# A transformer layer on one core: a new job table, bank use and prologue in the attention stage, and one exponential over two PSUM banks

## The diff under test

Both scores of a pair are now issued together, ahead of the products for the maxima, and one exponential of 1024 columns reads both banks; the next pair's scores wait for it. The `ring` halves serve the maxima only, and the transposes back of the output (`n`) go through `misc`, in round 5. Splitting the maxima moves from VectorE to GpSimd. The misc jobs follow two tables, `FIRST` and `STEADY`. In the prologue GpSimd no longer fills the Q and K buffers; SyncE writes the constant rows by DMA, ScalarE and TensorE no longer wait for the fills, the first two pairs of groups are turned first, and the second sequence's projections come later. VectorE takes the second sequence's statistics, after all of X has been loaded, ahead of its share of the rotation.

```diff
-    ROUNDS = [(G, r) for G in range(-4, NGT) for r in range(8) if (G, r) >= (-4, 6)]
-    TAIL = (NGT, 0)
+    ROUNDS = [(G, r) for G in range(-5, NGT) for r in range(8)]
+    TAIL = [(NGT, r) for r in range(4)]
...
-    A_LEAD = 7
-    A_TURN = [("xt", 0), ("xt", 1), ("qk", 0), ("qk", 1), ("qk", 2), ("qk", 3), ("v", 0), ("v", 1)]
...
+    FIRST = {(-5, 1): ("turn", 0, 0), (-5, 4): ("turn", 0, 1), (-5, 6): ("turn", 1, 0), (-4, 0): ("turn", 1, 1),
+             (-2, 2): ("xt", 1, 0), (-2, 4): ("xt", 1, 1), (-2, 6): ("qk", 1, 0), (-1, 0): ("qk", 1, 1),
+             (-1, 4): ("qk", 1, 2), (-1, 6): ("qk", 1, 3), (0, 5): ("turn", 2, 0), (0, 7): ("turn", 2, 1),
+             (1, 0): ("turn", 3, 0), (1, 2): ("turn", 3, 1), (0, 4): None, (0, 6): None, (1, 1): ("xt", 2, 0), (1, 4): ("xt", 2, 1),
+             (1, 6): ("qk", 2, 0), (2, 0): ("qk", 2, 1), (2, 2): ("qk", 2, 2), (2, 4): ("qk", 2, 3), (3, 1): None,
+             (3, 2): ("turn", 4, 0)}
+    STEADY = {(0, 0): ("turn", 1), (0, 1): ("v", 0), (0, 2): ("v", 1), (0, 4): ("xt", 0), (0, 6): ("xt", 1),
+              (1, 1): ("qk", 0), (1, 6): ("qk", 1), (2, 0): ("qk", 2), (2, 4): ("qk", 3),
+              (3, 1): ("turn", 0), (3, 4): ("turn", 0), (3, 6): ("turn", 1)}
 
     def misc_at(G, r):
 
         if r == 3:
             return ("m", G + 1, 0) if 0 <= G + 1 < NGT else None
-        if r in (6, 7):
-            return ("turn", turn_at(G), r - 6) if turn_at(G) is not None else None
-        if r in (1, 5):
-            what, n = A_TURN[(G + A_LEAD) % NG * 2 + r // 4]
...
+        if (G, r) in FIRST:
+            return FIRST[G, r]
+        if r == 5:
+            return ("n", G - 1, 0) if G > 0 else None
...
 (GpSimd)
-        for st in q_st + k_st:
-            last = nc.gpsimd.memset(st[:, :, :].bitcast(F32), 0.0)
-        last.then_inc(zero_done, 1)
-        pool.wait_ge(zero_done, 2)
-        for st in k_st:
-            for a in range(2):
-                last = nc.gpsimd.memset(st[64 * a + 32:64 * a + 64, :, :].bitcast(F32), 1.0)
-        last.then_inc(consts, 1)
...
+        def max_split(Gn):
...
+            nc.gpsimd.tensor_copy(part_r[:, :], maxima).then_inc(nm_hi, 1)
+            pool.wait_ge(nm_hi, Gn + 1)
+            nc.gpsimd.tensor_copy(parts[:, :, 0], part_r[:, :].bitcast(F32)).then_inc(nm_done, 1)
+            nc.gpsimd.tensor_tensor(parts[:, :, 1], maxima, part_r[:, :].bitcast(F32), ALU.subtract).then_inc(nm_done, 1)
...
 (ScalarE)
-                for a in range(2):
-                    act.wait_ge(sc_ps, R * 2 + a + 1)
-                    nc.scalar.activation(probs[r // 2 % 2][r % 2][:, a, :], score[:, a, :], ACT.Exp,
-                                         scale=HD ** -0.5).then_inc(exp_done, 1)
+                act.wait_ge(sc_ps, R + 1)
+                nc.scalar.activation(probs[r // 2 % 2][r % 2][:, :, :], score[:, :, :], ACT.Exp,
+                                     scale=HD ** -0.5).then_inc(exp_done, 1)
...
 (TensorE)
-        def scores(G, p, kt, a):
+        def scores(G, p, kt):
             R = G * 8 + kt * 2 + p
-            if kt == 0 and a == 0:
+            if kt == 0:
                 pe.wait_ge(max_placed[G % 2], 64 * (G // 2 + 1))
             if R > 0:
-                pe.wait_ge(exp_done, R * 2 - 1 + a)
+                pe.wait_ge(exp_done, R)
             q, k = operands(G, p)
-            rows = slice(64 * a, 64 * a + 64)
-            nc.tensor.matmul(score[:, a, :], k[rows, kt * P:(kt + 1) * P], q[rows, :], start=True, stop=True).then_inc(sc_ps, 1)
+            for a in range(2):
+                rows = slice(64 * a, 64 * a + 64)
+                last = nc.tensor.matmul(score[:, a, :], k[rows, kt * P:(kt + 1) * P], q[rows, :], start=True, stop=True)
+            last.then_inc(sc_ps, 1)
...
-        for G, r in ROUNDS + [TAIL]:
+        for G, r in ROUNDS:
             if 0 <= G < NGT:
-                scores(G, r % 2, r // 2, 0)
+                scores(G, r % 2, r // 2)
             if natural_at(G, r):
                 natural_scores(*natural_at(G, r))
-            if 0 <= G < NGT:
-                scores(G, r % 2, r // 2, 1)
-            if normalised_at(G, r) is not None:
-                turn_back(normalised_at(G, r))
             if av_at(G, r):
                 attend(*av_at(G, r))
             if misc_at(G, r):
                 misc_job(misc_at(G, r))
```

More of the change, by code:

```diff
@@ L45, in attention @@
     halves = sb("halves", [P, QT])
+    one_rows = sb("one_rows", [HD, N])
+    zero_rows = sb("zero_rows", [HD, N])
     zero = sb("zero", [P, D])
@@ L66, in attention @@
     turned = nc.dram_tensor("turned", (2, 2, 2, P, N), F32, kind="Internal").ap()
-    negmax = [sb(f"negmax{i}", [P, 2, QT, 2]) for i in range(2)]
-    parts = sb("parts", [P, QT, 2, 2, 2])
-    part_r = sb("part_r", [P, QT, 2, 2], F32R)
+    negmax = [sb(f"negmax{i}", [P, QT, GH]) for i in range(2)]
+    parts = sb("parts", [P, QT * GH, 2])
+    part_r = sb("part_r", [P, QT * GH], F32R)
     max_rows = sb("max_rows", [2 * GH, N], F32R)
@@ L81, in attention @@
         sem(x) for x in "zero_done filled x_first x_rest w_loaded tables".split())
-    w_hi_done, w_split, consts, ones_v, stats_done, aggr_done = (
-        sem(x) for x in "w_hi_done w_split consts ones_v stats_done aggr_done".split())
+    w_hi_done, w_split, consts, rows_set, ones_v, stats_done, aggr_done = (
+        sem(x) for x in "w_hi_done w_split consts rows_set ones_v stats_done aggr_done".split())
     var_done, rstd_done, xn_done, xt_ps, xth_done, xtl_done = (
@@ L114, in av_at @@
         return (Ga, kt) if 0 <= Ga < NGT else None
-    def normalised_at(G, r):
-        return G - 1 if r == 3 and G > 0 else None
     A_JOBS = [("xt", 0), ("xt", 1), ("qk", 0), ("qk", 1), ("qk", 2), ("v", 0), ("qk", 3), ("v", 1)]
-    A_LEAD = 7
-    A_TURN = [("xt", 0), ("xt", 1), ("qk", 0), ("qk", 1), ("qk", 2), ("qk", 3), ("v", 0), ("v", 1)]
-    def turn_at(G):
-        J = G // 2 + 2
-        return J if G % 2 == 0 and J < NGT // 2 else None
+    FIRST = {(-5, 1): ("turn", 0, 0), (-5, 4): ("turn", 0, 1), (-5, 6): ("turn", 1, 0), (-4, 0): ("turn", 1, 1),
[4 rows of a table added]
+             (3, 2): ("turn", 4, 0)}
+    STEADY = {(0, 0): ("turn", 1), (0, 1): ("v", 0), (0, 2): ("v", 1), (0, 4): ("xt", 0), (0, 6): ("xt", 1),
+              (1, 1): ("qk", 0), (1, 6): ("qk", 1), (2, 0): ("qk", 2), (2, 4): ("qk", 3),
+              (3, 1): ("turn", 0), (3, 4): ("turn", 0), (3, 6): ("turn", 1)}
     def misc_at(G, r):
@@ L131, in misc_at @@
             return ("m", G + 1, 0) if 0 <= G + 1 < NGT else None
-        if r in (6, 7):
-            return ("turn", turn_at(G), r - 6) if turn_at(G) is not None else None
-        if r in (1, 5):
-            what, n = A_TURN[(G + A_LEAD) % NG * 2 + r // 4]
[L136 to L140, removed]
-    MISC_BEFORE = {now[2]: before[2] for before, now in zip(MISC, MISC[1:])}
[L142 to L145, removed]
-        if normalised_at(G, r) is not None:
-            RING.append(("n", normalised_at(G, r)))
-    RING_AT = {use: i for i, use in enumerate(RING)}
+        if (G, r) in FIRST:
+            return FIRST[G, r]
+        if r == 5:
+            return ("n", G - 1, 0) if G > 0 else None
+        if (G % NG, r) not in STEADY:
+            return None
+        what, n = STEADY[G % NG, r]
+        if what == "turn":
+            b = (G + 5) // NG
+            return (what, 2 * b + n, int((G % NG, r) in ((0, 0), (3, 4)))) if 2 <= b < B else None
+        b = {"v": G + 4, "xt": G + 8, "qk": G // NG * NG + 8}[what] // NG
+        return (what, b, n) if (1 if what == "v" else 2) <= b < B else None
+    MISC = [(G, r, misc_at(G, r)) for G, r in ROUNDS if misc_at(G, r)] + [(NGT, 1, ("n", NGT - 1, 0))]
+    MISC_BEFORE = {now[2]: before[2] for before, now in zip(MISC, MISC[1:])}
     def number(Gn, p, t):
@@ L171, in norm_at @@
     def norm_at(G):
-        b = (G + A_LEAD + 1) // NG
-        return b if (G + A_LEAD + 1) % NG == 0 and 2 <= b < B else None
+        b = (G + 9) // NG
+        return 2 if G == 0 else b if G % NG == 3 and 3 <= b < B else None
     def sync_engine(sp):
@@ L193, in place @@
             if J >= 3:
-                sp.wait_ge(sc_ps, (J - 3) * 32 + 32)
+                sp.wait_ge(sc_ps, (J - 3) * 16 + 16)
             st = (q_st, k_st)[kind][J % 3]
@@ L209, in sync_engine @@
         sp.wait_ge(consts, 1)
[L210 to L215, removed]
+        for i in range(3):
+            for st, rows in ((q_st, zero_rows), (k_st, one_rows)):
+                for a in range(2):
+                    sp.dma_start(st[i][64 * a + 48:64 * a + 64, :, :].bitcast(F32),
+                                 rows[:, :].unsqueeze(1).broadcast_to([HD, 4, N])).then_inc(rows_set, 16)
+        sp.wait_ge(rows_set, 16 * 12)
+        for J in range(2):
+            for kind in range(2):
+                store(J, kind)
+                place(J, kind)
+        for G in range(-1, NGT):
+            J = G // 2 + 2
+            if G == 0:
+                store(2, 0)
+            if G == 1:
```

(115 more changed lines are left out.)

## The computation

```python
q, k, v = jnp.split(layernorm(x) @ w_qkv, 3, axis=-1)     # (8, 512, 256) each
q, k, v = (heads(q), heads(k), heads(v))                  # 16 heads of 16
q = q * cos + rotate_half(q) * sin
k = k * cos + rotate_half(k) * sin
dots = jnp.einsum('bhid,bhjd->bhij', q, k) * hd ** -0.5
attn = jax.nn.softmax(dots, axis=-1)
out = jnp.einsum('bhij,bhjd->bhid', attn, v)
x = x + layernorm(out @ w_out + b_out)
# then x = x + layernorm(top-2 of 16 experts + shared expert)
```

## Where the time went without the edit

| | |
|---|---|
| median of three runs | 1129.36 us |
| the profiled execution | 1126.05 us |
| its span | 1124.3 us |
| busy: PE / DVE / ACT / POOL | 76% / 64% / 54% / 32% |
| 300 to 400 us, busy: PE / DVE / ACT / POOL | 91.34 / 81.48 / 70.53 / 24.72 us |
| 300 to 400 us, granted TensorE clock | 1.00 |
| 50 to 75 us, busy PE; clock | 12.07 of 25 us; 0.50 |

### Its profile

The page is one execution under the profiler, slowest core; times in us unless marked ns, Lnnn a source line. Parts: engine busy times, 40 slices in busy tenths (PEclk is TensorE's granted clock), DMA queues, the critical chain, the costliest instruction groups (busy, mean ns, idle before and its releaser), DMA issues. The chain is left out here.

```text
span 1124.3 us, 16982 instructions
## 1 busy us (share of the span) xinstructions
PE 857.2 (76%) x4978; PEld 538.3 (48%) x4979; DVE 718.8 (64%) x1530; ACT 603.7 (54%) x1271; POOL 358.4 (32%) x345
## 2 busy tenths in 40 slices
PE   0567999999999999998874777339926999968762
PEld 0433444343444444343324666238715788857651
DVE  3547888787878878778814788563303666626766
ACT  1214777677766777677763665323303777733432
POOL 9332140504123140500001444226770111144763
PEclk9858999999999999999996877659967999979885
DMA  5053545545454554434102111002221555431433
GB/s 182 28 122 61 125 119 133 120 112 120 116 123 94 122 125 95 94 86 93 16 1 72 52 52 52 3 29 85 87 100 57 165 175 164 149 94 52 124 106 112
DMA packets 68706, 107.22 MB, mean 95 GB/s; under 512 B 9634, under 2 KB 38818, under 8 KB 68642
## 3 DMA queue, kind: packets, MB, share of 16 engines
q1 hardware_dynamic: 59618, 79.15, 28.7%
q0 software_dynamic: 9024, 27.27, 7.3%
HBM read 55.53 MB, written 50.33 MB: 94 GB/s over the span
## 5 line engine op out<-in xcount | busy, mean ns | idle before, releaser
L372 DVE TENSOR_REDUCE negmax<-ring 128x2 f32<-128x1024 f32 x256 | 310.3, 1221 | 88.6 <-PE ring L528 86.9
L327 ACT ACTIVATE probs<-score 128x512 f32<-128x512 f32 x512 | 282.2, 599 | 93.5 <-PE score L540 91.5
L540 PE MATMUL score<-q_st,k_st 64*128 64x512 f32 x512 | 203.8, 460 | 18.6 <-ACT probs L327 18.3
L528 PE MATMUL ring<-k_st,q_st 48*128 48x512 f32 x512 | 175.2, 464 | 10.7 <-DMA k_st<-turned 4.5
L540 PEld LDWEIGHTS score<-q_st,k_st 64*128 64x128 f32 x512 | 82.6, 186 | 160.3 <-ACT probs L327 92.2
L550 PE MATMUL av<-probs,v_aug 128*32 128x512 f32 x1024 | 137.2, 608 | 2.1 <-ACT probs L327 1.2
L157 POOL TENSOR_TENSOR scratch<-qk_raw,cos 128x512 f32<-128x512 f32 x30 | 38.4, 1279 | 263.9 <-ACT qk_raw L284 262.7
L1215 POOL DMA_INDIRECT rows_in<-O,slots_i x64 | 64.4, 1006 | 58.7 <-DVE slots_i L1201 31.8
L528 PEld LDWEIGHTS ring<-k_st,q_st 48*128 48x128 f32 x512 | 68.1, 190 | 25.4 <-DVE negmax L372 13.6
L1401 POOL DMA_INDIRECT e_picked<-rows_out,slots_i x64 | 64.7, 1011 | 24.0 <-issue 17.6
L1308 DVE TENSOR_TENSOR m_xlo<-m_bx,m_xhi 128x256 fp32r<-128x256 f32 x80 | 34.0, 425 | 52.0 <-ACT m_xhi L1289 52.0
(11 more groups left out here) (211 smaller groups left out, 2003.4 us busy)
## 6 DMA issues: line engine op xcount, KB each, us to landing
q_st<-turned SPq DMA_DIRECT2D x96, 128.0 KB, 4.1
k_st<-turned SPq DMA_DIRECT2D x96, 128.0 KB, 4.1
rows_in<-zero SPq DMA_DIRECT2D x20, 512.0 KB, 4.0
m_rows<-rows_in SPq DMA_DIRECT2D x40, 256.0 KB, 2.7
rows_out<-m_y POOLq DMA_DIRECT2D x20, 512.0 KB, 3.4
X<-in_x SPq DMA_DIRECT2D x8, 512.0 KB, 7.1
turned<-turned_hiq SPq DMA_DIRECT2D x16, 256.0 KB, 2.0
turned<-turned_loq SPq DMA_DIRECT2D x16, 256.0 KB, 2.0
```

Source lines behind the costliest of these rows:

```text
L327: nc.scalar.activation(probs[r // 2 % 2][r % 2][:, a, :], score[:, a, :], ACT.Exp, scale=HD ** -0.5).then_inc(exp_done, 1)
L372: nc.vector.tensor_reduce(negmax[Gn % 2][:, p, t, :], ring[RING_AT["nat", (Gn, p, t)] % 2][:, :, :], AX.X, ALU.max, negate=True).then_inc( ...
L528: last = nc.tensor.matmul(half[:, a, :], q[rows, t * P:(t + 1) * P], k[rows, :], start=True, stop=True)
L540: nc.tensor.matmul(score[:, a, :], k[rows, kt * P:(kt + 1) * P], q[rows, :], start=True, stop=True).then_inc(sc_ps, 1)
```

## On the chip

Run time went up by 3.4%.

The changed kernel took 1166.91 us (median; 1160.44 to 1179.76) beside 1128.74 us of the kernel before: ratio 1.0344, 95% interval 1.0309 to 1.0378, so 3.4% slower. Its profiled span is 1161.6 us. The ratios leave out two runs that fell into a slower state of the chip, one of the changed kernel and one of experiment 5, and the medians do not, so a ratio is not quite the quotient of two medians.

The account below looks back on a forecast made before the run. No engine was taken as full, in-order TensorE as nearest; a serial score-exponential loop was the strongest new cost. 1129 + 30 for the rounds - 16 for the earlier start gave about 1143 us, range 1106 to 1172.

Parts of the forecast that it names:

- The serial loop: Score pair to whole exponential to next pair: 0.59 + 1.04 + about 0.07 = 1.70 us at least, also in light rounds.
- VectorE's splitting of the maxima: Work that VectorE loses in the change; claimed to be hardly on the path, with no size given.
- The earlier start: Prologue without GpSimd's fills: first exponential, at 92.46 us before, expected 12 to 20 us earlier; 16 in the sum.
- The fills: GpSimd's fills in the prologue of the kernel before, ending at 26.18 us, said to hold up the first transposes.
- the term for the rounds: Extra time over all 256 rounds from waiting for the whole exponential and from jobs: 25 to 40 us, taken as 30.
- 16 heavy rounds at 1.8 us: Of 32 rounds, those with attention's product: 0.73 us for scores and maxima's products plus 1.06 for attention's.
- 16 light ones at 1.7: Of 32 rounds, those with little work, held at the loop's least time of 1.70 us.
- 9.5 us of jobs: Projections and transposes per 32 rounds, many hung on heavy rounds by the new table, adding in full there.
- 1 to 3 us of stalls: Waits for the one shared bank, added per 32 rounds to 65.5 us, against 63.4 before.
- The way to the other side: Jobs fill the loop's gaps, score pairs overlap better, rounds stay 1.98 us, earlier start kept: 1110 us; over 1% faster 0.27.

Follow-up runs that it names:

- experiment 5: The kernel before, one exponential per bank, with projections and transposes of X moved from rounds 1 and 5 to rounds 2 and 4: 1143.06 us, ratio 1.0232.

## Review

### Why the prediction was right in direction and too small in size

The forecast was 1143 us, 14 us slower; the kernel took 1166.9, 38 us slower than the 1128.7 beside it.

**The main cause.** Both scores of a pair wait for the whole exponential of the pair before, so no round is shorter than 1.68 us (0.60 from score to exponential, 1.02 for it, 0.06 to the next score). Rounds with little work, which took about 1.25 to 1.35 us with one exponential per bank, no longer make up time, while the new job table puts jobs into rounds that are already full. Three jobs of every four groups stand in round 6, behind attention's product, where TensorE also waits about 0.95 us until VectorE's normalisation leaves the bank that it now shares. Each half of this was undone alone: the changed kernel with one exponential per bank took 1130.8 us, and with the pair's exponential kept and those three jobs moved to the light round 7 it took 1130.0, against 1128 to 1130 of the kernel before in those comparisons. With the old table the kernel with the pair's exponential took 1129.4 us: there 4 of 32 rounds had lain well below the floor, with the new table 12. The changed kernel with two exponentials that the next pair waits for together stayed 4.6% above the kernel before, so the wait is what costs and not the length of the instruction.

**The serial loop was forecast at 1.70 us, with an exponential of 1.04 us.** Right: 1.68 and 1.025 us. VectorE's splitting of the maxima was put as hardly on the path; with it on GpSimd VectorE waits more for the products of the maxima (106.8 us of 400, 62.7 before), but no run moved it alone.

**The earlier start was forecast at 12 to 20 us.** Right: the first exponential starts at 77.52 us in place of 92.46. The fills held up the start as forecast, as far as the trace tells: ScalarE's first copy of a transposed X starts at 13.73 us in place of 30.14.

**The step that failed is the size of the term for the rounds: put at 25 to 40 us and taken as 30, it measured 51.3.** Of these, 32.5 us go when the changed kernel has one exponential per bank again, and 18.8 stay. The size went wrong in three places.

- Jobs on heavy rounds. For four groups, 32 rounds, which took 63.4 us before, the forecast had 16 heavy rounds at 1.8 us, 16 light ones at 1.7, 9.5 us of jobs, for which it gave no row, and 1 to 3 us of stalls: 66.5 to 68.5 us. Measured at full clock: 69.5. Attention's rounds without a job took 1.68 us, not 1.8: the forecast had added 0.73 and 1.06 us, but each product starts a little before the one ahead of it has ended, and such a round took 1.66 us before as well. The jobs therefore cost more than was thought, 69.5 - 32 x 1.68 = 15.7 us above the floor in place of 10.5 to 12.5 with the stalls. The three rounds 6 with a job hold 5.8 of these (3.27, 4.27 and 3.26 us), about 2.9 of it the waits for the normalisation.
- The clock. Groups 4 to 23 took 71.8 us for four on average, 2.3 more than the two quickest of their five sets of four, which ran at full clock throughout; the forecast had no term for stretches at 1.2 GHz. Over five sets this is about 11.5 us, and 0.3 us of it is left in the run with three jobs moved.
- Where the estimate applies. Its 3.1 to 5.1 us for four groups were extended over all 256 rounds, but the last eight groups have few jobs and lost 3.7 us together, the first four 5.4; the twenty between lost 42.2, 8.4 for four. That the total is no further from the forecast is in part luck: what was counted too much at the end offset some of what was missed in the middle.

**The way to the other side was put as light rounds' jobs filling the loop's gaps.** This is what the loop does allow, and the new table uses too little: with three jobs moved into light rounds, the rounds took 509.3 us in place of 545.2 (493.9 before), and the earlier start paid for the rest. That way also had the score pairs overlap better on TensorE, and they do, 0.50 us for both as for one before; but it did not shorten the heavy rounds, 1.68 us where they took 1.66.

**What the runs corrected in the explanation.** That the floor costs wherever jobs pile up is too simple. With the old table's projections and transposes of X moved onto attention's rounds, the kernel before took 1147.3 us with the pair's exponential and 1143.1 with one per bank, beside 1114.5 us unchanged on the same chip; the light rounds lost 4.3 us in four groups and the others gave 3.1 back, since with two exponentials the heavy ones had waited for their second score. In the changed kernel 12 light rounds lose 5.0 us and the others give only 1.9 back. The three rounds 6 with a job give nothing: they last 3.27, 4.27 and 3.26 us with either kind of exponential, as TensorE waits there for the normalisation in both. What the new table, bank use and prologue cost without the pair's exponential, 18.8 us in the rounds against a 13.7 us earlier start, was not taken apart by a run.

On the side-by-side scores, the Trainium skill's page "TensorEngine Tiling (Array Packing)", section Tiling Modes, says that different tiles of the array can load weights and multiply in parallel. The trace agrees for the row halves 0 to 63 and 64 to 127, with 0.50 us for the pair of products.

### What to carry to other kernels

A coarser wait sets a floor for every pass of the loop, so first ask how many passes lie well under it now (here 4 of 32 with the old table, 12 with the new): those are the ones that make up for the long ones. Work on another engine is then free only if it is placed into passes that stand at the floor; a job table made for finer waits has to be laid out again. In an in-order list, a job that reuses a bank belongs at least one pass behind the reader that empties it; look also at what stands ahead of that reader on its own engine, here a row maximum of 1.23 us. Normalising ahead of it was not tried.

### What was not expected of the hardware

The granted clock fell inside a stage that was over 80% busy on TensorE. The changed kernel's windows around one fall, and its TensorE timeline there:

```profile
310.00:313.00 3.00, 1.41 (x12) 0.72 (x8) 1.60 (x5) 1.27 (x2) 0.00 (x0) 1.00 1.07 133
313.00:317.00 4.00, 3.61 (x14) 1.24 (x16) 2.40 (x3) 1.27 (x2) 0.00 (x0) 0.50 0.53 137
```

```profile
311.04 0.66 PE L477 MATMUL misc<-identity,scratch 128*128 128x128 f32 x4 [0.95 <-DVE O L416]
311.62 0.50 PE L559 MATMUL score<-q_st,k_st 64*128 64x512 f32 x2
...
313.39 0.80 PE L559 MATMUL score<-q_st,k_st 64*128 64x512 f32 x2 [1.03 <-ACT probs L360]
...
314.55 1.93 PE L570 MATMUL av<-probs,v_aug 128*32 128x512 f32 x8
```

Before the fall to 1.2 GHz TensorE had waited 0.95 us for the normalisation in a round 6 and 1.03 us for the exponential in the round 7 behind it, and was busy 1.41 of 3 us. At half clock the pair of scores took 0.80 us in place of 0.50, attention's product 1.93 in place of 1.06. All five falls of the changed kernel in groups 4 to 23 (at 169.7, 292.5, 313.0, 435.9 and 456.4 us) begin in such a round 7 or in the round behind it. But ten such pairs of rounds were not followed by a fall, the one from 326.90 us in the timeline of the result among them. In the changed kernel with one exponential per bank, where round 6 waits as long and no score waits more than 0.6 us for an exponential, three falls between 100 and 500 us stand behind a round 7 as well. With the three jobs out of round 6 the clock stayed at 1.00 through 100 to 500 us. That the waits in round 6 set the falls off, and so cost a second time, is likely; no run isolated them from the rest of that move, and why only some were followed by a fall is open.
